# Output stage of an attention kernel: Wo first as one 512-column product, x added on GpSimd, then one folded product per token tile, and the side pieces placed anew

## The chip, the cores and the metric

One NeuronCore of one Trainium2 chip runs the whole kernel. The metric is device time in microseconds (us) for one execution; lower is better. Engine names are those of the profile: PE (TensorE matmul), PEld (TensorE weight load), DVE (VectorE), ACT (ScalarE), POOL (GpSimd), SP (SyncE, which issues the DMAs).

## What is computed

One post-norm transformer layer over 16 sequences of 512 tokens and 128 channels, 16 heads of 8 channels, all in float32:

```python
q, k, v = x @ wq.T, x @ wk.T, x @ wv.T              # per head: 512 x 8
q, k = rope(q), rope(k)
probs = softmax(q @ k.T / sqrt(8))                  # 16 heads, 512 x 512 each
x = layernorm(x + (probs @ v) @ wo.T)
x = layernorm(x + x @ sign(weight).T)
```

## The kernel before

**Tiles.** A batch is one sequence. Activations lie transposed in SBUF, channels on the 128 partitions and 512 tokens along them: `x_all[:, b, :]`. The 16 heads of a batch are taken four at a time, so there are 64 stages, `m = 4 * batch + group`. A stage has 8 steps; a step is one chunk of 128 keys for one pair of heads. The program counts steps with `at`. What repeats repeats every 32 steps, one batch, and I call `at` modulo 32 a **place**, 0 to 31.

**What one step does.** PE makes two score products 20 steps ahead (`scores`, L420, into the ring `r_ps`), from which DVE takes the negated row maxima (L617). The maxima are split into bfloat16 parts on POOL, transposed on PE (L457) and written by DMA as extra rows of the operand. For the current step PE makes two shifted score products (`shifted_scores`, L411, into `t_ps`), ACT takes their exponentials (L537), and four steps later PE multiplies these by the values (`weighted_values`, L434, into `o_ps`, four small products of two passes each).

**The ring.** `r_ps` has four banks (`RING = 4`) that all pieces other than the shifted scores and the weighted values take in turn: scores, transposes of maxima, query and key projections, values and the output. A piece waits until the reader of the piece four uses earlier is done:

```python
if n >= RING:
    last = RING_KINDS[n - RING]
    pe.wait_ge(read[last], RING_BEFORE[n - RING] + (2 if last == "value" else 1))
```

**Side pieces on PE.** Once per batch, each at a fixed place: query projection (place 2) and key projection (4) of a later batch (`projected`, L445), values (10, `values`, L450), output half 0 (22) and half 1 (30) of an earlier batch (`layer_out`, L467 and L468). Transposes of maxima stand at places 0, 8, 16 and 24. ACT copies each result out of the ring at the same place.

**The output stage.** Both layers are folded. The first layernorm's centring and `I + sign(weight)` are linear, and its scale drops into the second one. `w_x` holds [folded weight, centring], 128 x 256, and `w_att` is Wo times `w_x`, made once at the start (L520). For each tile of 128 tokens PE adds two products of 256 columns, `att_n` by `w_att` and `x` by `w_x`:

```python
pe.matmul(out, att_n[:, ts], w_att[...], start=True, stop=False)
mm = pe.matmul(out, x_all[:, b, ts], w_x[...], start=False, stop=True)
```

ACT copies a half (two tiles) to `z` (L567), POOL squares it (L750), DVE sums (L640, places 26 and 2), and POOL scales and leaves `y` (L718 to L727, place 5).

**How `att_n` comes about.** ACT copies the accumulated values out of `o_ps` at places 3 and 19 (`o_sum`, L577; `o_ps` is one bank, and the next group's weighted values wait for this copy). SP writes them to memory (L342), reads the denominators back (L351) and the numerators (L353). DVE takes reciprocals at place 11 (L633). SP writes these (L360) and reads them back spread over the heads (L365). POOL multiplies numerators and reciprocals (L743, place 18).

**Rope.** POOL rotates and splits queries and keys of a later batch in 14 operations (`rotate`, L674 to L689), one per place: 8 to 14 and 16 to 22. They need the projections and a copy with swapped halves that SP makes (L320, place 6). SP then writes the parts to memory (`spread`, L281, six DMAs, place 25), from where a stage's operand is gathered (`gather`, L293, four DMAs, places 6, 14, 22 and 30), each six steps ahead of its first score product.

**What sets the order.** Each engine has one program, written by hand with a loop over `at`; the functions `query_at`, `key_at`, `value_at`, `out_at` and calls of `prepared_at` and `batch_at` fix the places. All DMAs are issued by SP in one program order, so one that waits holds back those behind it.

Of the kernel before, what the change touches and what calls it, by code (L numbers as in the profile page):

```python
# [11 lines left out]
P = 128  # L12
# [76 lines left out]

def out_at(at, half):  # L90
    return batch_at(at, 6 + half, 6)


def ring_uses():

    kinds, before, count = [], [], {}
    for at in range(FIRST, LAST):
# [5 lines left out]
        if maxima_at(at) is not None:  # L103
            here.append("maxima")
        if out_at(at, 0) is not None or out_at(at, 1) is not None:
            here.append("out")
# [22 lines left out]
def body(nc, x_t, wq_t, wk_t, wv_t, wo_t, wf, rope_tab, ident_in, y_out):  # L129
# [8 lines left out]
    with ExitStack() as ctx:  # L138
# [12 lines left out]
        wo_in = sb("wo_in", [P, D])  # L151
# [7 lines left out]
        w_att = sb("w_att", [P, 2, D])  # L159
# [33 lines left out]
        att_n = sb("att_n", [P, SEQ])  # L193
        z = sb("z", [P, TILES, 2, D])
# [36 lines left out]
        v_full = sem("v_full")  # L231
        z_full = sem("z_full")
# [4 lines left out]
        maxima_read = sem("maxima_read")  # L237
        z_read = sem("z_read")
# [13 lines left out]
        att_ready = sem("att_ready")  # L252
        sq_ready = sem("sq_ready")
# [18 lines left out]
        def _(sp):  # L272
# [36 lines left out]
            for dst, src in ((wf_in, wf), (wo_in, wo_t)):  # L309
                sp.dma_start(dst[:, :], src).then_inc(wf_wo_in, 16)  # L310
# [3 lines left out]
            for at in range(FIRST, LAST):  # L314
                if (b := prepared_at(at, -8, 6, -15)) is not None:
# [52 lines left out]
                if (b := prepared_at(at, -5, 1, -2)) is not None:  # L368
# [20 lines left out]
        def _(pe):  # L389
            uses = iter(range(len(RING_KINDS)))  # L390
            t_uses = iter(range(STAGES * STEPS * 2))
            read = {"score": s_read, "qk": qk_read, "value": v_read, "maxima": maxima_read, "out": z_read}
# [30 lines left out]
            def weighted_values(m, c, half):  # L423
                if half == 0:
                    if c == 0:
                        pe.wait_ge(v_staged, m + 1)
                        if m == 0:
                            pe.wait_ge(w_read, 3)
# [56 lines left out]
            for at in range(FIRST, LAST):  # L485
# [6 lines left out]
                if (n := maxima_at(at)) is not None:  # L492
                    if n == 0:
                        pe.wait_ge(setup_g, SETUP_ALL)
                    transposed_maxima(n)
                for half in range(2):
# [20 lines left out]
                if at == -5:  # L517
# [265 lines left out]
```

## Time and profile before

| | us |
|---|---|
| median of 3 runs (lowest, highest) | 786.37 (785.56, 787.02) |
| the profiled execution's own time | 786.87 |
| its span, first to last instruction | 784.9 |
| PE busy | 732.8 (93% of the span) |
| DVE busy | 653.4 (83%) |
| ACT busy | 610.1 (78%) |
| POOL busy | 388.4 (49%) |

The page of the profile gives such totals, the span in 40 slices with the granted clock of TensorE, the chain of waits that ended last, and groups of instructions. The timeline lists instructions in order of time: start, duration, engine, line, operation, output and inputs, how many were merged into the row (x2), and in brackets the idle time of the engine just before with what ended it. A float32 product counts as two instructions. Ends on PE are modelled, so lengths on PE are best read from start to start. SPq rows are DMA issues.

### The profile page before, as it was taken

The numbers are of one execution on the slowest core, as the hardware profiler recorded it, in microseconds if no ns is written. First come the engines' busy times: TensorE is split into PE (matmuls) and PEld (weight loads), VectorE is DVE, ScalarE is ACT, GpSimd is POOL, SyncE is SP. The second block draws the span as 40 slices with busy tenths as digits, with TensorE's granted clock in tenths as the row PEclk, the third lists the DMA queues.
The fourth block names the chain that finished last, engine by engine and source line by source line (L and its number), as shares of the span: only waits on it lengthen the run. The fifth ranks groups of instructions, "written<-read, shape, count | busy, mean of one in ns | idle before, by whom it ended". The sixth has DMA issues, their size and how long they took to land.

```text
span 784.9 us, 18523 instructions
## 1 busy us (share of the span) xinstructions
PE 732.8 (93%) x6670; PEld 244.9 (31%) x6670; DVE 653.4 (83%) x1100; ACT 610.1 (78%) x1202; POOL 388.4 (49%) x676
## 2 busy tenths in 40 slices
PE   3699999999999999999999999999999999999943
PEld 1222233333333333333333333333333333333322
DVE  4499998999899899899899899899989899999200
ACT  0029997988889888888889898888888888888930
POOL 4176254563828365563818365472828455222113
PEclk8559999999999999999999999999999999999985
DMA  5533445353445545353445546353445535332111
GB/s 183 167 98 100 150 113 162 98 178 82 131 126 135 163 122 181 98 161 100 123 127 140 163 108 187 98 157 101 122 139 140 163 101 173 87 85 63 39 44 27
DMA packets 78954, 96.76 MB, mean 123 GB/s; under 512 B 15632, under 2 KB 50192, under 8 KB 78864
## 3 DMA queue, kind: packets, MB, share of 16 engines
q1 hardware_dynamic: 78864, 95.59, 42.8%
q8 instruction: 53, 0.87, 0.4%
q14 instruction: 37, 0.30, 0.1%
HBM read 47.58 MB, written 39.32 MB: 111 GB/s over the span
## 4 chain that ended last, share of the span: by engine, by line
PE 75%; DVE 17%; issue 4%; DMA 1%; POOL 1%; SPq 1%; ACT 0%; POOLq 0%
PE o_ps L434 28%; PE r_ps L420 19%; DVE neg_max L617 15%; PE t_ps L411 11%; PE r_ps L467 4%; PE r_ps L445 4%; PE r_ps L468 4%; PE r_ps L450 2%; DVE den_rcp L633 1%; PE r_ps L457 1%; DMA qk_slot<-qk_scr 0%; DMA qk_scr<-parts 0%; SPq L281 0%; DMA wq<-wq_t 0%; POOL sq L750 0%
## 5 line engine op out<-in xcount | busy, mean ns | idle before, releaser
L617 DVE TENSOR_REDUCE neg_max<-r_ps 128x1 f32<-128x512 f32 x1024 | 621.5, 678 | 73.3 <-PE r_ps L420 68.8
L537 ACT ACTIVATE probs<-t_ps 128x512 f32<-128x512 f32 x1024 | 548.1, 598 | 21.9 <-PE t_ps L411 11.0
L420 PE MATMUL r_ps<-qk_slot 48*128 48x512 bf16 x1024 | 323.4, 392 | 17.6 <-DMA qk_slot<-qk_scr 16.2
L434 PE MATMUL o_ps<-probs,v_slot 128*32 128x256 f32 x4096 | 326.3, 391 | 7.5 <-issue 7.5
L411 PE MATMUL t_ps<-qk_slot 51*128 51x512 bf16 x1024 | 305.0, 383 | 0.2 <-ACT probs L537 0.2
L420 PEld LDWEIGHTS r_ps<-qk_slot 48*128 48x128 bf16 x1024 | 72.6, 94 | 233.7 <-DVE neg_max L617 124.2
L434 PEld LDWEIGHTS o_ps<-probs,v_slot 128*32 128x32 f32 x4096 | 81.5, 108 | 196.4 <-issue 154.2
L697 POOL CAST max_parts<-neg_max 128x16 bf16<-128x16 f32 x64 | 12.6, 196 | 234.0 <-DVE neg_max L617 233.9
L567 ACT COPY z<-r_ps 128x512 f32<-128x512 f32 x32 | 18.7, 585 | 70.2 <-PE r_ps L468 70.2
L411 PEld LDWEIGHTS t_ps<-qk_slot 51*128 51x128 bf16 x1024 | 62.9, 94 | 13.0 <-ACT probs L537 6.6
L750 POOL TENSOR_TENSOR sq<-z 128x512 f32<-128x512 f32 x32 | 33.2, 1039 | 57.1 <-ACT z L567 56.8
L467 PE MATMUL r_ps<-w_att,att_n 128*128 128x256 f32 x128 | 42.9, 418 | 14.8 <-POOL att_n L743 14.8
L640 DVE TENSOR_REDUCE sums<-sq 128x4 f32<-128x512 f32 x32 | 21.6, 675 | 39.0 <-POOL sq L750 39.0
L674 POOL TENSOR_TENSOR rope_a<-qk_raw,cos_sin 128x512 f32<-128x512 f32 x30 | 38.2, 1272 | 13.5 <-ACT qk_raw L549 13.5
L549 ACT COPY qk_raw<-r_ps 128x512 f32<-128x512 f32 x30 | 17.6, 585 | 35.0 <-PE r_ps L445 34.9
L677 POOL TENSOR_TENSOR rope_b<-qk_swap,cos_sin 128x512 f32<-128x512 f32 x30 | 38.2, 1272 | 12.4 <-DMA qk_swap<-qk_raw 12.4
L468 PE MATMUL r_ps<-w_x,x_all 128*128 128x256 f32 x128 | 39.5, 391 | 0.0
L743 POOL TENSOR_TENSOR att_n<-att 128x512 f32<-128x512 f32 x16 | 20.3, 1272 | 38.2 <-DMA att<-rcp_scr 38.2
L679 POOL TENSOR_TENSOR rope_r<-rope_a,rope_b 128x512 f32<-128x512 f32 x30 | 38.0, 1268 | 2.4
L685 POOL TENSOR_TENSOR rope_rest<-rope_r,parts 128x512 f32<-128x512 f32 x30 | 34.7, 1158 | 2.4
L689 POOL TENSOR_TENSOR parts<-rope_rest,parts 128x512 bf16<-128x512 f32 x30 | 34.7, 1157 | 2.3
L467 PEld LDWEIGHTS r_ps<-w_att,att_n 128*128 128x128 f32 x128 | 22.8, 198 | 29.7 <-issue 16.1
(67 smaller groups left out, 353.3 us busy)
## 6 DMA issues: line engine op xcount, KB each, us to landing
qk_slot<-qk_scr SPq DMA_DIRECT2D x256, 128.0 KB, 3.2
qk_scr<-parts SPq DMA_DIRECT2D x32, 384.0 KB, 3.6
qk_scr<-parts SPq DMA_DIRECT2D x32, 256.0 KB, 3.5
o_scr<-o_sum SPq DMA_DIRECT2D x32, 256.0 KB, 2.0
qk_swap<-qk_raw SPq DMA_DIRECT2D x30, 256.0 KB, 3.8
x_all<-x_t SPq DMA_DIRECT2D x16, 256.0 KB, 3.8
qk_scr<-parts SPq DMA_DIRECT2D x32, 128.0 KB, 3.7
att<-o_scr SPq DMA_DIRECT2D x16, 256.0 KB
```

Source lines behind the costliest of these rows:

```text
L411: pe.matmul(t_ps[:, n % T_BANKS, :], qk_slot[rows, m % SLOTS, 1, u, P * c:P * c + P], qk_slot[rows, m % SLOTS, 0, u, :], start=True, stop= ...
L420: pe.matmul(r_ps[:, ring_bank("score"), :], qk_slot[rows, m % SLOTS, 0, u, P * c:P * c + P], qk_slot[rows, m % SLOTS, 1, u, :], start=True ...
L434: mm = pe.matmul(o_ps[32 * j:32 * j + 32, cols], v_slot[:, m % V_SLOTS, c, j, :], probs[:, c, j // 2, j % 2, cols], start=(c == 0 and m % ...
L467: pe.matmul(out, att_n[:, ts], w_att[:, :, :].rearrange("p a d -> p (a d)"), start=True, stop=False)
L468: mm = pe.matmul(out, x_all[:, b, ts], w_x[:, :, :].rearrange("p a d -> p (a d)"), start=False, stop=True)
L537: act.activation(probs[:, c, u, h, :], t_ps[:, n % T_BANKS, :], ACT.Exp, scale=SCALE).then_inc(p_ready, 1)
L617: dve.tensor_reduce(neg_max[:, m % 3, h, u, c:c + 1], r_ps[:, next(score_banks), :], AX.X, ALU.max, negate=True).then_inc(s_read, 1)
L674: op = pool.tensor_tensor(rope_a[:, :], qk_raw[:, b % 2, side, :], cos_sin[:, 0, :], ALU.mult)
L677: op = pool.tensor_tensor(rope_b[:, :], qk_swap[:, b % 2, side, :], cos_sin[:, 1, :], ALU.mult)
L679: op = pool.tensor_tensor(rope_r[:, :], rope_a[:, :], rope_b[:, :], ALU.add)
L685: op = pool.tensor_tensor(rope_rest[:, :], rope_r[:, :], parts[:, side, 0, :], ALU.subtract)
L689: op = pool.tensor_tensor(parts[:, side, 2, :], rope_rest[:, :], parts[:, side, 1, :], ALU.subtract)
```

## The change

- Wo is no longer folded into `w_att`. `wo` is loaded with its rows in the order of `att_n`'s partitions, and one new product per batch, `mixed_heads` (PE, place 20), makes Wo times `att_n` for all 512 tokens, transposed. ACT copies it to `mixed` (place 20), POOL adds x to give `x_mixed` (place 22, one operation of 128x512).
- `layer_out` then has one product per token tile, `x_mixed` by `w_x`: four of 256 columns per batch, not eight. The product for `w_att` at the start and its copy are gone.
- Places move: query 2 to 4, key 4 to 10, values 10 to 14, output halves 22 and 30 to 26 and 30. Swap of halves (SP) 6 to 12, rope (POOL) 8 to 14 and 16 to 22 becomes 14 to 27, `spread` (SP) 25 to 28. Squares (POOL) 24 and 0 become 28 and 0, sums (DVE) 26 and 2 become 30 and 2. `att_n` (POOL, 18) stays.

```diff
 def query_at(at):
-    return prepared_at(at, -8, 2, -19)
+    return prepared_at(at, -8, 4, -19)
 def key_at(at):
-    return prepared_at(at, -8, 4, -17)
+    return prepared_at(at, -7, 2, -17)
 def value_at(at):
-    return prepared_at(at, -7, 2, -15)
+    return prepared_at(at, -7, 6, -15)
+def mixed_at(at):
+    return batch_at(at, 6, 4)
 def out_at(at, half):
-    return batch_at(at, 6 + half, 6)
+    return batch_at(at, 7, 2 + 4 * half)
...
-                if (b := prepared_at(at, -8, 6, -15)) is not None:
+                if (b := prepared_at(at, -7, 4, -15)) is not None:
                     sp.wait_ge(qk_read, b * 2)
...
-                if (b := prepared_at(at, -5, 1, -2)) is not None:
+                if (b := prepared_at(at, -5, 4, -2)) is not None:
                     sp.wait_ge(rope, rope_count(b, 1, ROPE_STEPS))
...
+            def mixed_heads(b):
+                bank = ring_bank("mixed")
+                pe.wait_ge(att_ready, b + 1)
+                pe.matmul(r_ps[:, bank, :], wo[:, :], att_n[:, :], start=True, stop=True).then_inc(mixed_full, 1)
+
             def layer_out(b, half):
                 bank = ring_bank("out")
                 if half == 0:
-                    pe.wait_ge(att_ready, b + 1)
+                    pe.wait_ge(x_mixed_ready, b + 1)
                 for i in range(2):
                     ts = slice(P * (2 * half + i), P * (2 * half + i) + P)
-                    out = r_ps[:, bank, 2 * D * i:2 * D * i + 2 * D]
-                    pe.matmul(out, att_n[:, ts], w_att[:, :, :].rearrange("p a d -> p (a d)"), start=True, stop=False)
-                    mm = pe.matmul(out, x_all[:, b, ts], w_x[:, :, :].rearrange("p a d -> p (a d)"),
-                                   start=False, stop=True)
+                    mm = pe.matmul(r_ps[:, bank, 2 * D * i:2 * D * i + 2 * D], x_mixed[:, ts],
+                                   w_x[:, :, :].rearrange("p a d -> p (a d)"), start=True, stop=True)
...
-                if at == -5:
-                    pe.wait_ge(w_read, 2)
-                    pe.wait_ge(wf_wo_in, 2 * 16)
-                    pe.matmul(o_ps[:, 0:2 * D], wo_in[:, :], w_x[:, :, :].rearrange("p a d -> p (a d)"),
-                              start=True, stop=True).then_inc(w_full, 1)
...
+                if (b := mixed_at(at)) is not None:
+                    act.wait_ge(mixed_full, b + 1)
+                    if b:
+                        act.wait_ge(x_mixed_ready, b)
+                    act.copy(mixed[:, :], r_ps[:, next(mixed_banks), :]).then_inc(mixed_read, 1)
...
-                    if (b := batch_at(at, 7 + half, 2)) is not None:
+                    if (b := batch_at(at, 7 + half, 6 - 4 * half)) is not None:
                         dve.wait_ge(sq_ready, 2 * b + half + 1)
...
-                        if (b := prepared_at(at, -7 + side, step, -16 + side * ROPE_STEPS + step)) is not None:
+                        if (b := prepared_at(at, -7 + (6 + side * ROPE_STEPS + step) // STEPS, (6 + side * ROPE_STEPS + step) % STEPS,
+                                                  -16 + side * ROPE_STEPS + step)) is not None:
                             rotate(b, side, step)
...
                     if b:
-                        pool.wait_ge(z_full, 2 * b)
+                        pool.wait_ge(mixed_full, b)
                     pool.tensor_tensor(att_n[:, :], att[:, 0, :], att[:, 1, :], ALU.mult).then_inc(att_ready, 1)
+                if (b := batch_at(at, 6, 6)) is not None:
+                    pool.wait_ge(mixed_read, b + 1)
+                    if b:
+                        pool.wait_ge(z_full, 2 * b)
+                    pool.tensor_tensor(x_mixed[:, :], mixed[:, :], x_all[:, b, :], ALU.add).then_inc(x_mixed_ready, 1)
```

How this moves instructions, at the places that the prediction speaks of. On PE before, the end of place 21 and the output half at place 22 (L467 and L468 are the products by `w_att` and `w_x`, L420 the scores, L411 the shifted scores, L434 the weighted values):

```order
L434 MATMUL o_ps<-probs,v_slot 32x256 x4
L467 MATMUL r_ps<-w_att,att_n 128x256 [waits att_ready,s_read]
L468 MATMUL r_ps<-w_x,x_all 128x256
L467 MATMUL r_ps<-w_att,att_n 128x256
L468 MATMUL r_ps<-w_x,x_all 128x256
L420 MATMUL r_ps<-qk_slot 128x512 [waits s_read]
```

On PE after, the end of place 19, the new product at place 20 and the rest of that step (scores are now L430, shifted scores L421, weighted values L445):

```order
L445 MATMUL o_ps<-probs,v_slot 32x256 x4
L474 MATMUL r_ps<-att_n,wo 128x512 [waits att_ready,s_read]
L430 MATMUL r_ps<-qk_slot 128x512 [waits s_read,gather_done1]
L421 MATMUL t_ps<-qk_slot 128x512 [waits p_ready] x2
L430 MATMUL r_ps<-qk_slot 128x512 [waits s_read,gather_done1]
L445 MATMUL o_ps<-probs,v_slot 32x256 [waits p_ready,o_read,v_staged]
```

PE now asks for `att_n` (`att_ready`) at place 20 rather than 22, just ahead of the weighted values that wait for ACT's copy of `o_ps` (`o_read`). A folded half at places 26 and 30 is now two products:

```order
L482 MATMUL r_ps<-w_x,x_mixed 128x256 [waits x_mixed_ready,s_read]
L482 MATMUL r_ps<-w_x,x_mixed 128x256
```

On SP, the DMA issues from a batch's `o_sum` write at place 5 to the read of the spread reciprocals at place 15. Before:

```order
L342 DMA o_scr<-o_sum 128x512
L320 DMA qk_swap<-qk_raw 64x1024 x2
L293 DMA qk_slot<-qk_scr 64x1024 x4
L351 DMA den<-o_scr 128x1x64
L353 DMA att<-o_scr 128x1x512
L376 DMA y_out<-y 128x4x128
L327 DMA qk_slot<-max_t 3x8x128 x2
L360 DMA rcp_scr<-den_rcp 128x64
L293 DMA qk_slot<-qk_scr 64x1024 x4
L365 DMA att<-rcp_scr 128x1x512
```

After:

```order
L352 DMA o_scr<-o_sum 128x512
L303 DMA qk_slot<-qk_scr 64x1024 x4
L361 DMA den<-o_scr 128x1x64
L363 DMA att<-o_scr 128x1x512
L386 DMA y_out<-y 128x4x128
L337 DMA qk_slot<-max_t 3x8x128 x2
L330 DMA qk_swap<-qk_raw 64x1024 x2
L370 DMA rcp_scr<-den_rcp 128x64
L303 DMA qk_slot<-qk_scr 64x1024 x4
L375 DMA att<-rcp_scr 128x1x512
```

The swap has moved from ahead of the gather of place 6 to just ahead of the reciprocals' write.

## Rows read from the trace of the kernel before

**Rows 1.** The page: granted clock by slices, the chain by engine, and the gather's landing.

```profile
PEclk8559999999999999999999999999999999999985
...
PE 75%; DVE 17%; issue 4%; DMA 1%; POOL 1%; SPq 1%; ACT 0%; POOLq 0%
...
qk_slot<-qk_scr SPq DMA_DIRECT2D x256, 128.0 KB, 3.2
```

**Rows 2.** Timeline of PE, places 24 of one batch to 20 of the next.

```profile
261.04 0.24 PE L457 MATMUL r_ps<-ident_b,max_parts 128*48 128x128 bf16 x1
...
261.20 0.39 PE L420 MATMUL r_ps<-qk_slot 48*128 48x512 bf16 x1
...
266.75 0.39 PE L420 MATMUL r_ps<-qk_slot 48*128 48x512 bf16 x1
...
268.04 0.70 PE L467 MATMUL r_ps<-w_att,att_n 128*128 128x256 f32 x2
...
269.97 0.39 PE L420 MATMUL r_ps<-qk_slot 48*128 48x512 bf16 x1
...
274.57 1.13 PE L445 MATMUL r_ps<-x_all,wq 128*128 128x512 f32 x2
...
275.63 0.39 PE L420 MATMUL r_ps<-qk_slot 48*128 48x512 bf16 x1
...
286.81 0.39 PE L420 MATMUL r_ps<-qk_slot 48*128 48x512 bf16 x1
...
293.46 0.24 PE L457 MATMUL r_ps<-ident_b,max_parts 128*48 128x128 bf16 x1
...
295.25 0.39 PE L420 MATMUL r_ps<-qk_slot 48*128 48x512 bf16 x1
...
299.58 0.64 PE L434 MATMUL o_ps<-probs,v_slot 128*32 128x256 f32 x8 [0.40 <-issue]
```

**Rows 3.** Timeline of ACT: the copy of `o_ps` at place 19.

```profile
298.89 0.59 ACT L577 COPY o_sum<-o_ps 128x512 f32<-128x512 f32 x1
```

**Rows 4.** Timeline of DVE: the start, places 10 to 19, and the sums after place 26.

```profile
37.05 20.50 DVE L617 TENSOR_REDUCE neg_max<-r_ps 128x1 f32<-128x512 f32 x34 [0.91 <-PE r_ps L420]
...
287.23 2.48 DVE L617 TENSOR_REDUCE neg_max<-r_ps 128x1 f32<-128x512 f32 x4 [0.58 <-PE r_ps L420]
...
289.63 0.54 DVE L633 RECIPROCAL den_rcp<-den 128x64 f32<-128x64 f32 x1
...
290.10 11.98 DVE L617 TENSOR_REDUCE neg_max<-r_ps 128x1 f32<-128x512 f32 x20
...
309.60 0.67 DVE L640 TENSOR_REDUCE sums<-sq 128x4 f32<-128x512 f32 x1
```

**Rows 5.** Timeline of POOL: first rope operation, `att_n` in this batch and two batches earlier.

```profile
210.25 1.28 POOL L743 TENSOR_TENSOR att_n<-att 128x512 f32<-128x512 f32 x1 [2.33 <-DMA att<-rcp_scr]
...
283.54 1.27 POOL L674 TENSOR_TENSOR rope_a<-qk_raw,cos_sin 128x512 f32<-128x512 f32 x1
...
297.56 1.27 POOL L743 TENSOR_TENSOR att_n<-att 128x512 f32<-128x512 f32 x1 [0.89 <-DMA att<-rcp_scr]
```

**Rows 6.** Timeline of SP's issues: gathers at places 6 and 14, reciprocals' read, spread.

```profile
280.89 3.74 SPq L293 DMA_DIRECT2D qk_slot<-qk_scr  x4
...
290.64 2.42 SPq L293 DMA_DIRECT2D qk_slot<-qk_scr  x4
...
293.10 0.66 SPq L365 DMA_DIRECT2D att<-rcp_scr  x1
...
303.44 4.03 SPq L281 DMA_DIRECT2D qk_scr<-parts  x6
```

**Rows 7.** Timeline: the first 512-column projection, and the last batch's output.

```profile
27.61 2.07 PE L445 MATMUL r_ps<-x_all,wq 128*128 128x512 f32 x2
...
768.71 1.26 POOL L743 TENSOR_TENSOR att_n<-att 128x512 f32<-128x512 f32 x1 [11.67 <-DMA att<-rcp_scr]
...
776.62 0.58 ACT L567 COPY z<-r_ps 128x512 f32<-128x512 f32 x1 [2.13 <-PE r_ps L468]
```

More of the change, by code:

```diff
@@ L104, in ring_uses @@
             here.append("maxima")
+        if mixed_at(at) is not None:
+            here.append("mixed")
         if out_at(at, 0) is not None or out_at(at, 1) is not None:
@@ L158, in body @@
         w_x = sb("w_x", [P, 2, D])
-        w_att = sb("w_att", [P, 2, D])
         cos_sin = sb("cos_sin", [P, 2, SEQ])
@@ L193, in body @@
         att_n = sb("att_n", [P, SEQ])
+        mixed = sb("mixed", [P, SEQ])
+        x_mixed = sb("x_mixed", [P, SEQ])
         z = sb("z", [P, TILES, 2, D])
@@ L231, in body @@
         v_full = sem("v_full")
+        mixed_full = sem("mixed_full")
         z_full = sem("z_full")
@@ L237, in body @@
         maxima_read = sem("maxima_read")
+        mixed_read = sem("mixed_read")
         z_read = sem("z_read")
@@ L252, in body @@
         att_ready = sem("att_ready")
+        x_mixed_ready = sem("x_mixed_ready")
         sq_ready = sem("sq_ready")
@@ L308, in _ @@
             sp.dma_start(ident[:, :], ident_in).then_inc(ident_done, 16)
-            for dst, src in ((wf_in, wf), (wo_in, wo_t)):
+            for dst, src in ((wf_in, wf), (wo, wo_rows)):
                 sp.dma_start(dst[:, :], src).then_inc(wf_wo_in, 16)
@@ L391, in _ @@
             t_uses = iter(range(STAGES * STEPS * 2))
-            read = {"score": s_read, "qk": qk_read, "value": v_read, "maxima": maxima_read, "out": z_read}
+            read = {"score": s_read, "qk": qk_read, "value": v_read, "maxima": maxima_read, "mixed": mixed_read, "out": z_read}
             def ring_bank(kind):
@@ L427, in weighted_values @@
                         if m == 0:
-                            pe.wait_ge(w_read, 3)
+                            pe.wait_ge(w_read, 2)
+                            pe.wait_ge(wf_wo_in, 2 * 16)
                         if m % 2 == 0 and m:
@@ L516, in _ @@
                     pe.matmul(o_ps[:, 0:D], w_x[:, 1, :], wf_cen[:, :], start=True, stop=True).then_inc(w_full, 1)
-                if at == -5:
-                    pe.wait_ge(w_read, 2)
-                    pe.wait_ge(wf_wo_in, 2 * 16)
-                    pe.matmul(o_ps[:, 0:2 * D], wo_in[:, :], w_x[:, :, :].rearrange("p a d -> p (a d)"),
-                              start=True, stop=True).then_inc(w_full, 1)
         @block.scalar
         def _(act):
-            qk_banks, value_banks, maxima_banks, out_banks = \
-                ring_banks("qk"), ring_banks("value"), ring_banks("maxima"), ring_banks("out")
+            qk_banks, value_banks, maxima_banks, mixed_banks, out_banks = \
+                ring_banks("qk"), ring_banks("value"), ring_banks("maxima"), ring_banks("mixed"), ring_banks("out")
             t_uses = iter(range(STAGES * STEPS * 2))
@@ L561, in _ @@
                         .then_inc(maxima_read, 1)
+                if (b := mixed_at(at)) is not None:
+                    act.wait_ge(mixed_full, b + 1)
+                    if b:
+                        act.wait_ge(x_mixed_ready, b)
+                    act.copy(mixed[:, :], r_ps[:, next(mixed_banks), :]).then_inc(mixed_read, 1)
                 for half in range(2):
@@ L577, in _ @@
                     act.copy(o_sum[:, j % 2, :], o_ps[:, :]).then_inc(o_read, 1)
-                for n, dst in ((0, wf_cen[:, :]), (1, w_x[:, 0, :]), (2, w_att[:, :, :].rearrange("p a d -> p (a d)"))):
+                for n, dst in ((0, wf_cen[:, :]), (1, w_x[:, 0, :])):
                     if at == -12 + 4 * n:
                         act.wait_ge(w_full, n + 1)
-                        act.copy(dst, o_ps[:, 0:2 * D if n == 2 else D]).then_inc(w_read, 1)
+                        act.copy(dst, o_ps[:, 0:D]).then_inc(w_read, 1)
         @block.vector
@@ L741, in _ @@
                     if b:
+                        pool.wait_ge(mixed_full, b)
+                    pool.tensor_tensor(att_n[:, :], att[:, 0, :], att[:, 1, :], ALU.mult).then_inc(att_ready, 1)
+                if (b := batch_at(at, 6, 6)) is not None:
+                    pool.wait_ge(mixed_read, b + 1)
+                    if b:
                         pool.wait_ge(z_full, 2 * b)
-                    pool.tensor_tensor(att_n[:, :], att[:, 0, :], att[:, 1, :], ALU.mult).then_inc(att_ready, 1)
+                    pool.tensor_tensor(x_mixed[:, :], mixed[:, :], x_all[:, b, :], ALU.add).then_inc(x_mixed_ready, 1)
                 for half in range(2):
-                    if (b := batch_at(at, 7 + half, 0)) is not None:
+                    if (b := batch_at(at, 7 + half, 4 - 4 * half)) is not None:
                         pool.wait_ge(z_read, 2 * b + half + 1)
```

7 lines of the change are left out of this document (4 added, 3 removed).

## The prediction

> **What bounds the kernel now.** I read the chain of waits first: PE holds 75% of it, DVE 17% [rows 1]. The granted clock of PE is at its upper level, 2.4 GHz, from the fourth of 40 slices to the third from last [rows 1]. Then the timeline of PE over one batch, from start to start [rows 2]. From place 10 (286.81) to the transpose of place 16 (293.46) are six bare steps in 6.65 us, 1.108 each. A transpose adds 0.16 (261.04 to 261.20). The query projection adds 1.06 (274.57 to 275.63); the key's has the same shape and the values' as many columns, so I count 1.06 for each. An output half adds 1.93 (268.04 to 269.97). A batch of work is 32 x 1.108 + 4 x 0.16 + 3 x 1.06 + 2 x 1.93 = 43.1 us.
>
> Three gaps lie on top [rows 2]. Place 29 takes 1.29 (266.75 to 268.04): 0.18 too long. Place 16 takes 1.79 with its transpose (293.46 to 295.25) where 1.27 would do: 0.52. At place 20 the weighted values start after 0.40 us of idling. Together 1.10 us per batch, which gives 44.2.
>
> The first two are DVE's [rows 4]. Twenty maxima take 11.98 us, about 0.597 each and 1.195 per step, against PE's 1.108: DVE falls 0.087 behind at every bare step, and the ring lets it lag by only about one step. The reciprocals delay the next maximum by 0.47 (289.63 to 290.10), the sums by 0.6, going by the neighbouring 0.67. A side piece on PE lets DVE catch up: after the values it idled 0.58 and began 0.42 after place 10 (287.23 against 286.81). From there, place 16's second score waits for the eleventh maximum: 287.23 + 11 x 0.597 + 0.47 = 294.27, and the next place came 0.98 after that. With this I count the new order.
>
> The third gap is ACT's copy of the one bank `o_ps`, 298.89 to 299.48 [rows 3]; the weighted values of place 20 started 0.10 later.
>
> **The output pieces.** Two sizes fix the price: 1.06 for 512 columns and 1.93 for 1024 [rows 2], so 0.87 per 512 columns and 0.19 per piece whatever its size. The new Wo product has the query projection's shape, 1.06. Each folded half keeps 512 columns, 1.06. So 3.18 replace 3.86 and 0.68 us go per batch. I count 15 batches (the last is a case of its own): **-10.2 us**. PE is the limit there as long as DVE's 39.9 us per batch (64 x 0.597 + 0.47 + 2 x 0.6) stay below PE's.
>
> "FP8 and Floating Point Precision" in the Trainium skill, section TensorE Precision Notes, says that true FP32 takes four passes through the array. An estimate from it, 512 columns fewer x 4 / 2.4 GHz, is 0.853 us per batch and 12.8 in all, 2.6 more than I take. The difference is the 0.19 of the third piece.
>
> **The spacing.** Large PE pieces stood at places 2, 4, 10, 22, 30, with 12 and 8 steps bare; they will stand at 4, 10, 14, 20, 26, 30, never more than six apart. I walk round the batch. From 10, 14, 20 and 26, with at most six steps each, DVE loses at most 6 x 0.087 = 0.52 plus the 0.47 of the reciprocals and is back before the next piece ends. In particular place 16 starts only two steps after the values, and place 29 follows 26 by three. What is left is the stretch from 30 to 4: the sums now stand right behind place 30. Its third maximum ends 0.42 + 3 x 0.597 + 0.6 = 2.81 after the place starts, the next place comes 0.98 later at 3.79, and PE alone would be there at 3 x 1.108 + 0.16 = 3.48. So 0.31 is lost at place 0, and some 0.08 at place 8, as DVE enters place 4 about 0.2 late. That makes 0.39. The wait for `o_ps` at place 20 vanishes, since ACT copies it while PE makes the Wo product. So 1.10 - 0.39 = 0.71 us go, in the 13 batches that have all the pieces: **-9.2 us**. In the two later ones I count the 0.40 of the `o_ps` copy alone: **-0.8 us**.
>
> **The new product's wait.** PE will ask for `att_n` two places earlier, and everything behind it on PE is held while it waits. Now `att_n` ends at 297.56 + 1.27 = 298.83, 12.02 after place 10's start; POOL had waited 0.89 for the DMA [rows 5], whose issue at 293.10 came when the gather's four issues were through [rows 6]. The new PE is at the product after ten steps, the values and a transpose: 10 x 1.108 + 1.06 + 0.16 = 12.3 us. That leaves 0.3 us, less a wake-up of some 0.1. Two batches earlier POOL waited 2.33, not 0.89 [rows 5]: such a batch will cost PE 1.2 us. POOL itself isn't late: its rope starts about 4 us after place 10, behind the split at place 13, and five operations of at most 1.3 us [rows 5] come before `att_n`. I take 0.15 us per batch in 13 batches, **+2.0 us**. The ends are nothing, and 1.3 us in each (below).
>
> **The last batch.** Nothing covers its output. From the end of `att_n` (769.97) to ACT's last copy (776.62) go 6.65 us for eight products [rows 7], in a slice at half clock [rows 1]. Afterwards come the Wo product at half clock (2.07, as the first projection took), ACT's copy 0.59 [rows 3], the add, a POOL operation like `att_n`, 1.27, some 0.4 of handing over, and four products, 3.4, half of 6.65 rounded up as the clock will hardly rise: 7.75. **+1.1 us**.
>
> **At no cost.** The product for `w_att` at the start went beside 34 maxima in 20.50 us without a break [rows 4], so DVE sets the pace there; without that cover it would bring 1.2 us. The copy on ACT falls into the time when PE makes the Wo product. The add on POOL (1.27) follows at place 22, four steps before place 26 needs it. The gather, swap and spread are the same DMAs in a new order.
>
> **Sum.** -10.2 - 9.2 - 0.8 + 2.0 + 1.1 = -17.1 us. The profiled execution took 786.87 (span 784.9), so 769.8; the median of the runs is 0.5 below that execution, hence **769.3 us**.
>
> **Rivals.**
> *No wait at all.* DVE is never late and `att_n` always ready: 2.0 + 13 x 0.39 = 7.1 us better, **762.2**. For it: the even spacing; against it: two sums within four places, and the row with 2.33.
> *DVE keeps the gaps.* The spacing does not do what it says, because DVE's debt is only moved to other places: 9.2 + 0.8 come back, **779.3**. For it: 1.195 against 1.108 in every step; against it: DVE idled 0.58 behind a side piece.
> *`att_n` comes late every time.* The swap now stands just ahead of the reciprocals' write. Right behind the swap the gather's issues took 3.74 us instead of 2.42 [rows 6]; if that happens to the gather of place 14, the read of the reciprocals goes out 1.3 later and PE waits 1.1 in each of 13 batches, 14.3 instead of 2.0: **781.6**. Against it: in between are some 2 us and the reciprocals.
> "DMA: Bandwidth & Descriptors" in the Trainium skill, section "Two DMAs through the same engine are not ordered", says that descriptors of one queue start in order, which would put the reciprocals behind the swap; the slow gather agrees with that, and this rival is what it would come to.
> *The gather of place 30 comes late, and the kernel gets slower.* The spread now ends later: from the first rope operation to the spread's issue went 19.9 us (283.54 to 303.44) [rows 5, 6]. Counted from place 10, rope starts at 4 and takes 19.9 plus the add, less one split, some 0.3 more: 24.2. The spread's issues take 4.03 and the gather's 2.42 [rows 6], and the last, issued 0.6 before, lands after 3.2 [rows 1]: 33.2. PE needs it at place 4, 26 steps and the pieces between: 26 x 1.108 + 5 x 1.06 + 0.48 + 0.31 = 34.9. The reserve of 1.7 us decides. Three us late would eat the whole gain (13 x 1.3); at four it is 13 x 2.3 = 30 us, **799**. Against it: POOL is busy less than half the time, and its order is free of new waits apart from the copy by ACT.
>
> **How the numbers follow.** Chances: the forecast 0.55, no wait 0.17, DVE keeps the gaps 0.11, `att_n` late 0.12, gather late 0.05. The range from 761 to 779 takes in the forecast with its bounds, the first rival and most of the second; the last two lie outside, about 0.2. A measurement of this kernel can tell about 0.2% (1.6 us) from no change. All cases but the last are faster; I leave a little for mixtures of the last two: faster 0.90, same 0.04, slower 0.06.
>
> **What would show it.** A batch on PE should take about 43 us instead of 44.4. Steps stay at 1.108, the Wo product and each half at 1.06; the 0.40 at place 20 and the gap at place 16 are gone; about 0.3 stands at place 0. The wait of the Wo product for `att_n` should be well below 1 us in most batches. POOL's wait for the reciprocals' DMA stays, as they still come through the same queue. The prediction is wrong if PE idles ahead of the product or at place 4 in each batch, if maxima become slower than 0.597 beside POOL's add, or if the last batch costs over 3 us more.

## Result and profile after the change

| | before | after |
|---|---|---|
| median of 4 runs each, side by side (lowest, highest) | 785.96 us (785.02, 787.02) | 773.45 us (770.35, 774.92) |
| ratio, 95% interval | | 0.9835 (0.9801 to 0.987) |
| the profiled execution's own time, span | 786.87, 784.9 | 774.21, 772.2 |

The kernel became faster by 12.5 us; the forecast was 17.1. The page of the changed kernel, the same lines as [rows 1] and the totals ahead of them:

```profile
PE 722.0 (94%) x6572; PEld 221.7 (29%) x6572; DVE 653.8 (85%) x1100; ACT 617.7 (80%) x1217; POOL 406.8 (53%) x692
...
PEclk9558999999999999999999999999999999999975
...
PE 78%; DVE 9%; issue 4%; DMA 3%; POOL 2%; SPq 2%; POOLq 0%; ACT 0%; DVEq 0%
...
qk_slot<-qk_scr SPq DMA_DIRECT2D x256, 128.0 KB, 3.3
```

DVE's share of the chain fell from 17% to 9%, while its busy time stayed: PE waits less often for a maximum. DMA rose from 1% to 3%. Two digits of the clock line differ at the start: the fourth slice is 8, not 9, and the first is 9, not 8.

The timeline of PE over one batch, places 24 to 20, to be read from start to start like [rows 2] (L430 scores, L445 weighted values, L456 query and key, L461 values, L468 transposes, L474 the new product, L482 the folded halves):

```profile
260.62 1.13 PE L482 MATMUL r_ps<-w_x,x_mixed 128*128 128x256 f32 x4
261.68 0.39 PE L430 MATMUL r_ps<-qk_slot 48*128 48x512 bf16 x1
...
269.39 0.24 PE L468 MATMUL r_ps<-ident_b,max_parts 128*48 128x128 bf16 x1
269.56 0.39 PE L430 MATMUL r_ps<-qk_slot 48*128 48x512 bf16 x1
...
270.14 0.39 PE L430 MATMUL r_ps<-qk_slot 48*128 48x512 bf16 x1
...
271.02 0.39 PE L430 MATMUL r_ps<-qk_slot 48*128 48x512 bf16 x1
...
291.08 0.24 PE L468 MATMUL r_ps<-ident_b,max_parts 128*48 128x128 bf16 x1
...
292.36 0.39 PE L430 MATMUL r_ps<-qk_slot 48*128 48x512 bf16 x1
...
295.12 0.64 PE L445 MATMUL o_ps<-probs,v_slot 128*32 128x256 f32 x8
295.69 1.13 PE L474 MATMUL r_ps<-att_n,wo 128*128 128x512 f32 x2
296.75 0.39 PE L430 MATMUL r_ps<-qk_slot 48*128 48x512 bf16 x1
...
297.28 0.64 PE L445 MATMUL o_ps<-probs,v_slot 128*32 128x256 f32 x8
```

A folded half costs 1.06 (260.62 to 261.68), and so does the new product (295.69 to 296.75). Place 16 takes 1.28 with its transpose (291.08 to 292.36) where [rows 2] had 1.79. At place 0 the second score starts 0.58 after the first (269.56 to 270.14), as it waits for a maximum behind the sums: the place takes 1.46 beyond its transpose. At place 20 the weighted values follow their score, as elsewhere, without the 0.40 of idling.

In the batch shown the product waits for nothing. In the batch before it (first fence: PE; second: POOL in both batches) it does:

```profile
251.47 0.64 PE L445 MATMUL o_ps<-probs,v_slot 128*32 128x256 f32 x8
252.77 0.67 PE L474 MATMUL r_ps<-att_n,wo 128*128 128x512 f32 x1 [0.66 <-POOL att_n L760]
```

```profile
251.35 1.27 POOL L760 TENSOR_TENSOR att_n<-att 128x512 f32<-128x512 f32 x1 [1.73 <-DMA att<-rcp_scr]
...
294.11 1.28 POOL L760 TENSOR_TENSOR att_n<-att 128x512 f32<-128x512 f32 x1 [0.89 <-DMA att<-rcp_scr]
```

From the last weighted values to the product go 1.30 us here (251.47 to 252.77), 0.57 without a wait (295.12 to 295.69): 0.73 lost. Measured this way in each of the first 15 batches (numbered from 0), the waits are 0, 0.13, 0.72, 0.73, 0, 0, 0.39, 0, 0, 0.39, 0, 0, 0.77, 0.94 and 0.63: 4.7 us. The waits of PE, before and after (us in total, times, longest; the last batch's long one is the 14.8 and the 14.6):

```profile
PE r_ps L467 <- POOL att_n L743: 14.8, 1, 14.8
PE o_ps L434 <- issue: 7.5, 18, 0.6
```

```profile
PE r_ps L474 <- POOL att_n L760: 18.0, 6, 14.6
PE r_ps L430 <- DMA qk_slot<-qk_scr: 15.3, 1, 15.3
...
PE o_ps L445 <- issue: 0.8, 2, 0.4
```

The 18 idle times ahead of the weighted values are 2, and the product's five listed waits stand in their place (two more, of 0.3, are listed as waits for DVE, whose maximum came last there). The gather is waited for once, at the start: the one of place 30 is never late.

The last batch, from the timeline:

```profile
754.50 1.26 POOL L760 TENSOR_TENSOR att_n<-att 128x512 f32<-128x512 f32 x1 [11.45 <-DMA att<-rcp_scr]
755.90 2.05 PE L474 MATMUL r_ps<-att_n,wo 128*128 128x512 f32 x2 [14.56 <-POOL att_n L760]
757.99 0.59 ACT L577 COPY mixed<-r_ps 128x512 f32<-128x512 f32 x1 [15.99 <-PE r_ps L474]
758.65 1.26 POOL L765 TENSOR_TENSOR x_mixed<-mixed,x_all 128x512 f32<-128x512 f32 x1 [2.89 <-ACT mixed L577]
760.06 3.75 PE L482 MATMUL r_ps<-w_x,x_mixed 128*128 128x256 f32 x8 [2.11 <-POOL x_mixed L765]
...
763.85 0.59 ACT L583 COPY z<-r_ps 128x512 f32<-128x512 f32 x1 [1.12 <-PE r_ps L482]
```

From the end of `att_n` (755.76) to the end of ACT's last copy (764.44) are 8.68 us, against 7.23 before (769.97 to 777.20 [rows 7]): 1.45 more. As `att_n` ended 0.2 sooner after the last step (17.45 instead of 17.67), the end of the span lies 1.2 later by it.

Last, the start. The busy time of the engines in stretches of 2 us, with the granted clock after POOL's column, before and after:

```profile
58.00:60.00 2.00, 1.85 (x10) 0.55 (x10) 1.17 (x2) 1.71 (x4) 0.00 (x0) 0.76 0.87 291
60.00:62.00 2.00, 2.00 (x14) 0.41 (x14) 1.93 (x5) 1.93 (x5) 0.47 (x3) 1.00 0.05 15
```

```profile
62.00:64.00 2.00, 2.00 (x16) 0.34 (x12) 1.38 (x3) 1.09 (x2) 0.00 (x0) 0.50 0.51 140
64.00:66.00 2.00, 2.00 (x24) 0.56 (x24) 1.45 (x4) 1.31 (x3) 0.00 (x0) 0.92 0.32 85
```

Before, the clock went to its upper level, to stay there until the last batch, at 58.95, now at 64.32, and steps 4 and 5 took 1.98 us each instead of 1.11. PE reached step 20 at 82.20 instead of 80.17: 2.0 us were lost before any batch had its output made. This is one profile of each kernel.

### The profile page after: what moved, and what is told of

It reads as the page before. It is cut to its first block, busy times and chain, and to the rows that moved or that the text cites. A ratio compares the mean times of both kernels' runs of the same rounds, so it can differ in the third digit from the quotient of the medians.

```text
span 772.2 us, 18404 instructions
## 1 busy us (share of the span) xinstructions
PE 722.0 (94%) x6572; PEld 221.7 (29%) x6572; DVE 653.8 (85%) x1100; ACT 617.7 (80%) x1217; POOL 406.8 (53%) x692
## 4 chain that ended last, share of the span: by engine, by line
PE 78%; DVE 9%; issue 4%; DMA 3%; POOL 2%; SPq 2%; POOLq 0%; ACT 0%; DVEq 0%
PE o_ps L445 32%; PE r_ps L430 19%; PE t_ps L421 13%; DVE neg_max L633 8%; PE r_ps L482 5%; PE r_ps L456 4%; PE r_ps L474 2%; PE r_ps L461 2%; DMA att<-rcp_scr 2%; SPq L303 1%; PE r_ps L468 1%; POOL att_n L760 1%; DVE sums L656 0%; DMA qk_slot<-qk_scr 0%; DMA qk_scr<-parts 0%
## 5 line engine op out<-in xcount | busy, mean ns | idle before, releaser
L430 PE MATMUL r_ps<-qk_slot 48*128 48x512 bf16 x1024 | 324.3, 394 | 16.3 <-DMA qk_slot<-qk_scr 15.3
L445 PE MATMUL o_ps<-probs,v_slot 128*32 128x256 f32 x4096 | 327.2, 392 | 0.8 <-issue 0.8
L421 PE MATMUL t_ps<-qk_slot 51*128 51x512 bf16 x1024 | 307.5, 385 | 0.0
L430 PEld LDWEIGHTS r_ps<-qk_slot 48*128 48x128 bf16 x1024 | 72.2, 94 | 238.1 <-DVE neg_max L633 139.3
L445 PEld LDWEIGHTS o_ps<-probs,v_slot 128*32 128x32 f32 x4096 | 81.1, 108 | 190.6 <-issue 152.9
L421 PEld LDWEIGHTS t_ps<-qk_slot 51*128 51x128 bf16 x1024 | 63.0, 94 | 13.8 <-ACT probs L548 6.3
L482 PE MATMUL r_ps<-w_x,x_mixed 128*128 128x256 f32 x128 | 37.7, 420 | 2.1 <-POOL x_mixed L765 2.1
L474 PE MATMUL r_ps<-att_n,wo 128*128 128x512 f32 x32 | 18.7, 667 | 18.7 <-POOL att_n L760 18.0
L577 ACT COPY mixed<-r_ps 128x512 f32<-128x512 f32 x16 | 9.4, 587 | 24.1 <-PE r_ps L474 24.1
```

The costliest lines, as they stand in the source:

```text
L421: pe.matmul(t_ps[:, n % T_BANKS, :], qk_slot[rows, m % SLOTS, 1, u, P * c:P * c + P], qk_slot[rows, m % SLOTS, 0, u, :], start=True, stop= ...
L430: pe.matmul(r_ps[:, ring_bank("score"), :], qk_slot[rows, m % SLOTS, 0, u, P * c:P * c + P], qk_slot[rows, m % SLOTS, 1, u, :], start=True ...
L445: mm = pe.matmul(o_ps[32 * j:32 * j + 32, cols], v_slot[:, m % V_SLOTS, c, j, :], probs[:, c, j // 2, j % 2, cols], start=(c == 0 and m % ...
L474: pe.matmul(r_ps[:, bank, :], wo[:, :], att_n[:, :], start=True, stop=True).then_inc(mixed_full, 1)
L482: mm = pe.matmul(r_ps[:, bank, 2 * D * i:2 * D * i + 2 * D], x_mixed[:, ts], w_x[:, :, :].rearrange("p a d -> p (a d)"), start=True, stop= ...
```

## Experiments

The question was where 4.4 of the 17.1 us went: into the wait for `att_n` (4.7 instead of 2.0), the start (2.0), or losses that I had put at nothing. The rivals were that the new places do nothing by themselves, and that DVE keeps its gaps. Below, "excess" is what the steps of a batch take over 32 bare steps of 1.108, a mean over 12 batches (steps 36 to 420), from PE's starts: 8.95 us before, 7.70 after. Each ratio is to the kernel before, run on the same chip.

**The new places alone**, all of them (the lines below are part of the edit), with the old eight output products and the old product at the start (against the kernel before):

```diff
-    return prepared_at(at, -8, 2, -19)
+    return prepared_at(at, -8, 4, -19)
...
-    return prepared_at(at, -7, 2, -15)
+    return prepared_at(at, -7, 6, -15)
...
-    return batch_at(at, 6 + half, 6)
+    return batch_at(at, 7, 2 + 4 * half)
...
-                    if (b := batch_at(at, 7 + half, 2)) is not None:
+                    if (b := batch_at(at, 7 + half, 6 - 4 * half)) is not None:
...
```

> The old products (two per token tile, w_att made at the start) at the new places. The pieces keep their price (two halves of 1.93 us). If the walk round the batch is right, the 0.52 us at place 16 and the 0.18 at place 29 go, the 0.40 at place 20 stays because no product covers the copy of o_ps, and 0.3 to 0.4 appears at places 0 and 8: 0.3 us less per batch, about 4 us in 13 batches; against that, PE's clock comes up late at the start as in the changed kernel, +2 us: about 784 us against 786. Rival, the places bring most of the gain by themselves: under 779. Rival, the places only move DVE's debt: 788.

Measured: 784.22 us, ratio 0.9978 (0.9968 to 0.9988). The excess is 8.66. The gaps of places 16 and 29 are gone, but 0.36 appears at place 0 and 0.47 stays at place 20, where the row of the weighted values has the same idling as [rows 2]:

```profile
292.72 0.24 PE L457 MATMUL r_ps<-ident_b,max_parts 128*48 128x128 bf16 x1
...
294.00 0.39 PE L420 MATMUL r_ps<-qk_slot 48*128 48x512 bf16 x1
...
298.33 0.64 PE L434 MATMUL o_ps<-probs,v_slot 128*32 128x256 f32 x8 [0.40 <-issue]
```

So the spacing does what the order promised (1.28 from the transpose of place 16 to the next place) but is worth 0.29 per batch by itself: the 0.4 of `o_ps` belongs to the product. The 2 us at the start that the expectation counted in didn't appear: with the new places of query and key the clock rose at 60.93, and step 20 came at 80.74.

**The new products alone**, with the queries, keys, values, rope, swap and spread back at their old places, and the output halves and sums at their new ones (against the changed kernel):

```diff
-    return prepared_at(at, -8, 4, -19)
+    return prepared_at(at, -8, 2, -19)
...
-    return prepared_at(at, -7, 6, -15)
+    return prepared_at(at, -7, 2, -15)
...
```

> The new product, the add and the folded halves (places 20, 22, 26 and 30), with query, key, values, rope, swap and spread at their old places. Pieces: 0.68 us less in 15 batches, 10.2. The gap of 0.52 at place 16 stays, 0.40 at place 20 goes, 0.3 appears at place 0. The values stand ahead of the reciprocals now, so PE is at the product only 11.8 us after place 10 began, not 12.3, and att_n is ready at 12.1 or later: 0.5 us of waiting per batch, +6. The last batch costs +1.2. Together about 780 us. Rival, the places brought nothing: 773, as the changed kernel. Rival, all of the gain hangs on the places: 786.

Measured: 784.71 us, 0.9977 (0.9966 to 0.9988), some 5 us worse than I expected. The excess is 8.61. The halves cost 1.06 each and the 0.4 of `o_ps` is gone, but place 16 keeps its gap and the product now waits 0.63 in an average batch, against 0.18 in the changed kernel:

```profile
293.50 0.24 PE L468 MATMUL r_ps<-ident_b,max_parts 128*48 128x128 bf16 x1
...
295.29 0.39 PE L430 MATMUL r_ps<-qk_slot 48*128 48x512 bf16 x1
...
298.04 0.64 PE L445 MATMUL o_ps<-probs,v_slot 128*32 128x256 f32 x8
298.88 1.10 PE L474 MATMUL r_ps<-att_n,wo 128*128 128x512 f32 x2 [0.20 <-POOL att_n L759]
```

The reason is in what PE does between the reciprocals (place 11) and the product (20). With the values at place 14, PE spends 1.09 us there that it doesn't spend when they stand at 10; the gap at place 16 gives 0.51 of it back. PE asks 0.58 sooner (11.83 us after place 10's start, not 12.41), and the wait grew by 0.45. This is most of why the two parts gain about 2 us each and together 12.5: the moved values are cover for the new wait. Per batch the parts gain 0.29 and 0.34, together 1.25: of the 0.62 over, 0.45 is this wait. The other 0.17 or so is the net loss at places 0 and 29 (0.36 lost, 0.18 won), which each part has by itself, as the new places of halves and sums are in both.

**The read of the reciprocals ahead of the gather of place 14**, to make `att_n` earlier:

```diff
-                if (b := batch_at(at, 5, 7)) is not None:
+                if (b := batch_at(at, 5, 5)) is not None:
```

> The changed kernel with one DMA moved: SP issues the read of the spread reciprocals right after their write, ahead of the gather of place 14, not behind it. In the changed kernel PE waited for att_n in 8 of 15 batches, 4.5 us in all. If the wait comes from the issue being behind the gather, att_n comes about 1 us earlier and nearly all 4.5 us go: about 769 us, and the row of the product shows no idle time in the middle batches. Rival, the transfer itself is slow because other transfers share the queue: att_n comes no earlier, 773.

Measured: 772.12 us, 0.9811 (0.9797 to 0.9826): too little to tell from the change itself. In ordinary batches `att_n` came some 0.5 earlier, but those had next to no wait. The waits of batches 2 and 13 went, those of batches 3, 6, 9 and 12 stayed (0.39, 1.12, 0.43, 0.65), and batch 14 has 1.08: 3.7 us in all, 1.0 less. In batches 3, 6, 9 and 12 the read is now held up not by the gather but by the write of the reciprocals, which lands late. The views of DMA in the changed kernel, from the reciprocals on, show the late write for batch 3 (242.5 to 247.5) and batch 4 (286 to 291); the last column of the second row is the write's time from issue to landing:

```profile
q8 instruction: 1, 0.02, 1.6%
...
rcp_scr<-den_rcp SPq DMA_DIRECT2D x1, 32.0 KB, 3.2
```

```profile
q1 hardware_dynamic: 524, 0.82, 68.2%
...
rcp_scr<-den_rcp SPq DMA_DIRECT2D x1, 32.0 KB, 1.8
```

In batch 3 one packet of queue q8 (16 KB of instructions) is under way as the write is, and the write takes 3.2 us instead of 1.8. In batch 4 the list of queues has q1 alone. Among the first 13 batches such packets start 1.3 to 2.5 us after the reciprocals do in batches 2, 3, 6, 9 and 12, just the five with a wait over 0.13. In these five the gather's four issues are slow too (2.79 to 3.63 us, 2.38 to 2.40 in the others), so in the changed kernel the read behind them goes out late as well. The other traces agree: in the ten profiles with the reciprocals at place 11, batches 0 to 12, the 79 writes with no packet of instructions under way landed after 1.46 to 1.83 us, 50 of the 51 others after 1.86 to 3.45.

**The reciprocals one place earlier as well** (place 10), with the early read, and nothing else:

```diff
-                if (b := batch_at(at, 5, 7)) is not None:
+                if (b := batch_at(at, 5, 5)) is not None:
...
-                if (b := batch_at(at, 5, 3)) is not None:
+                if (b := batch_at(at, 5, 2)) is not None:
```

> The changed kernel with the wait for att_n alone taken away as far as it goes: the reciprocals behind place 10 instead of 11 and their read ahead of the gather of place 14; the sums, the start and the last batch stay as changed. In the changed kernel PE waited 4.7 us for att_n in all; in the kernel with everything at once 0.8 us were left. If that wait is the term that I took too small, about 4 us go, 769.5 against 773.5, and a batch without instruction fetch takes 43.0 us. Rival, the time is taken elsewhere and the waits only stood beside it: 772 or more.

Measured: 768.88 us, 0.977 (0.9756 to 0.9785). The waits are gone but for one of 0.16, the list of waits has only the last batch's, and 4.6 us went from the median:

```profile
PE r_ps L474 <- POOL att_n L760: 14.2, 1, 14.2
```

So the wait for `att_n` costs what its sum said, and nothing else took its place. The write of the reciprocals, though issued 1.2 earlier, landed no sooner in ordinary batches: it now took 3.0 us (below, at "`att_n` late every time"). Counted from place 10's start it landed 0.9 to 1.3 us sooner than with the early read alone in the late batches 3, 9 and 12; in batch 6 it took 4.4, and that batch has the 0.16. The early reciprocals by themselves weren't tried.

**The product one place later** (21, the add at 23):

```diff
-    return batch_at(at, 6, 4)
+    return batch_at(at, 6, 5)
...
-                if (b := batch_at(at, 6, 6)) is not None:
+                if (b := batch_at(at, 6, 7)) is not None:
```

> The changed kernel with the Wo product one place later (21, the add at 23). PE then asks for att_n 1.1 us later, so nearly all of the 4.5 us of waiting go; but nothing covers ACT's copy of o_ps at place 20 any more, and 0.4 to 0.5 us per batch come back in 15 batches, 6 to 7 us. Net 2 to 3 us more than the changed kernel: about 776. Rival, the copy is hidden anyway now that DVE no longer holds PE up: 769. Rival, att_n's wait was no loss because DVE needed the time: 779 or more.

Measured: 778.01 us, 0.9892 (0.9878 to 0.9905): slower than the changed kernel by 4.6. In the first 15 batches the product doesn't wait, but the weighted values of place 20 do, as before the change:

```profile
PE r_ps L474 <- POOL att_n L760: 14.6, 1, 14.6
PE o_ps L445 <- issue: 7.1, 17, 0.6
```

The product at place 20 is therefore worth the 0.47 that ACT's copy of `o_ps` costs in each batch, more than its own wait. Besides, the output half of place 26 took 0.09 longer per batch, with the add one place later.

**The sums apart**: behind places 1 and 8, normalising at place 11, `y` written at place 15:

```diff
-                    if (b := batch_at(at, 7 + half, 6 - 4 * half)) is not None:
+                    if (b := batch_at(at, 8 + half, 1 - half)) is not None:
...
-                if (b := batch_at(at, 8, 5)) is not None:
+                if (b := batch_at(at, 9, 3)) is not None:
...
-                if (b := batch_at(at, 9, 0)) is not None:
+                if (b := batch_at(at, 9, 7)) is not None:
```

> The changed kernel with DVE's two sums moved from behind places 30 and 2 to behind places 1 and 8 (POOL's scaling to place 11, the output's DMA to place 15). In the changed kernel place 0 took 0.36 us too long in each batch and place 8 0.09, which I put down to the sums standing right behind place 30. By the walk round the batch the sums fit behind 1 and 8 without making PE wait: both excesses go, 0.45 us in 13 batches, 5.9 us less: about 767.5 us against 773.5. Rival, DVE's debt of 0.087 per step makes the gap, wherever the sums stand: it comes back at places 2 to 4 or 10, 773.

Measured: 770.93 us, 0.9811 (0.9794 to 0.9829): 2.5 us less than the changed kernel where 5.9 were expected, and by the time alone too little to tell from it. The 0.36 and the 0.08 at places 0 and 8 are gone altogether, so they were the sums'. But the waits for `att_n` went up to 9.7 us. The write of `y` now follows right behind the read of the reciprocals; whether it is that which delays the read was not tried.

**The first query and key at steps 2 and 4**, as before the change, to see whether the start is theirs:

```diff
 def query_at(at):
+    if at in (2, 4):
+        return 2 if at == 2 else None
...
 def key_at(at):
+    if at in (4, 10):
+        return 2 if at == 4 else None
```

> The changed kernel, but the first query and key projections inside the loop (batch 2) stand at steps 2 and 4 as in the kernel before, not 4 and 10. In the changed kernel the granted clock of PE stayed at half until 64 us, before until 59 us, and step 16 was reached 2.1 us later. If the two projections that PE now lacks in steps 2 to 4 are the reason, the clock rises at 59 to 60 us again, step 36 comes about 2 us earlier: about 771.5 us. Rival, the reason is the product for w_att that is gone from the start: the clock still rises at 64 us, 773.

Measured: 772.35 us, 0.9819 (0.9805 to 0.9834). The clock rose at 61.70, step 20 came at 81.00. **The start's product put back**, its result unused, was the other suspect:

```diff
+                if at == -5:
+                    pe.wait_ge(w_read, 2)
+                    pe.wait_ge(wf_wo_in, 2 * 16)
+                    pe.matmul(o_ps[:, 0:2 * D], wo[:, :], w_x[:, :, :].rearrange("p a d -> p (a d)"), start=True, stop=True)
```

> The changed kernel with one more product on PE at step -5, of the size of the one that the change took away (its result is not used). PE's clock rose at 64.3, 63.9, 64.1 and 60.7 us in four kernels with the changed start, at 59.0, 60.4, 60.9 and 61.0 in the kernel before (twice) and in those that keep its product or its query at step 2. If the missing product makes the late rise, it comes by 61.5 us and about 1.5 us go: 772. Rival, the places of query and key make it, or chance: 64 us in the profile and 773.5.

Measured: 772.28 us, 0.9822 (0.9809 to 0.9835), clock up at 61.42, step 20 at 80.82. Both are within the noise of the change's own time. **The kernel before once more**, to see how much the rise varies:

> The kernel before once more, for the time at which the granted clock of PE rises for good: 58.95 us in its first profile, 64.32 in that of the changed kernel. If the rise belongs to the program, it is within 1 us of 59 again. If it differs from run to run whatever the program, it may lie anywhere from 58 to 65.

It rose at 60.39, step 20 at 80.39 (786.01 us). With the change's start unaltered the rise came at 64.32, 63.89 (early read), 64.10 (product at 21), 66.21 (reciprocals early) and 60.68 (sums apart): later in four of five profiles. One profile each can't settle which part of the start does it.

**All of it together**: early read, early reciprocals, sums apart, first query and key as before, and the last batch's product, copy and add in two halves:

```diff
+def pieces(b):
+    return [slice(0, SEQ)] if b < BATCH - 1 else [slice(0, SEQ // 2), slice(SEQ // 2, SEQ)]
...
-                pe.matmul(r_ps[:, bank, :], wo[:, :], att_n[:, :], start=True, stop=True).then_inc(mixed_full, 1)
+                for n, cols in enumerate(pieces(b)):
+                    if n:
+                        pe.wait_ge(o_read, STAGES // 2)
+                    pe.matmul(o_ps[:, cols] if n else r_ps[:, bank, cols], wo[:, :], att_n[:, cols],
+                              start=True, stop=True).then_inc(mixed_full, 1)
...
```

> All that the runs point to at once: the sums behind places 1 and 8; the read of the reciprocals ahead of the gather, the reciprocals themselves behind place 10, not 11; the first query and key at steps 2 and 4; and for the last batch alone the Wo product, its copy and the add in two halves, the second in the bank of o_ps. Of 773.5 us go 5.9 for places 0 and 8, 4 for the waits for att_n, 1.2 at the start and 1.9 in the last batch: about 760.5. Rival, the gains overlap (DVE's waits absorb those of PE): 765.

Measured: 760.92 us, 0.9675 (0.9662 to 0.9688): it beats both kernels. The excess is 7.12, of which the pieces are 7.07; the waits come to 0.8 us in all. In the last batch the halves overlap:

```profile
744.71 1.19 PE L485 MATMUL r_ps<-att_n,wo 128*128 128x256 f32 x2 [13.93 <-POOL att_n L774]
...
746.51 1.46 POOL L780 TENSOR_TENSOR x_mixed<-mixed,x_all 128x256 f32<-128x256 f32 x2 [1.94 <-ACT mixed L591]
...
747.38 3.75 PE L494 MATMUL r_ps<-w_x,x_mixed 128*128 128x256 f32 x8 [0.62 <-POOL x_mixed L780]
```

From the product's start to the folded ones are 2.67 us (744.71 to 747.38), against 4.16 in the changed kernel (755.90 to 760.06): 1.49 less, as much as the 1.45 that the last batch had cost.

## Why the prediction held, and where its sum was off

The time lay within the range, 4.2 us above the forecast. Two terms came out worse than forecast, the wait for `att_n` by 2.7 us and the start by 2.0; the gaps gave 0.7 more than forecast, which hid a part of it.

| term | predicted | in the profiles |
|---|---|---|
| pieces | -10.2 | -10.2 (0.68 x 15) |
| gaps, 13 batches | -9.2 | -9.9 (1.20 to 0.44 per batch, 0.76 x 13) |
| `o_ps` in the two later batches | -0.8 | -0.8 (steps 452 to 511, less pieces and waits; not the copy by itself) |
| wait for `att_n` | +2.0 | +4.7 |
| last batch | +1.1 | +1.2 at the end of the span |
| start | 0 | +2.0 (one profile each) |
| sum | -17.1 | -13.0 (spans: -12.7) |

**Pieces.** The steps stayed at 1.108 and each piece of 512 columns took 1.06, the values 1.09. The estimate from "FP8 and Floating Point Precision" in the Trainium skill, section TensorE Precision Notes, 0.853 per batch, was too high by 0.17: four passes price the columns, but a third piece brings its own 0.19.

**Spacing.** DVE's debt came out where it was counted: nothing at places 16 and 29, 0.36 at place 0 (0.31 forecast), 0.08 at place 8. That the first of these hangs on the sums was shown by moving them. The rival that DVE keeps its gaps is out, and the `o_ps` copy is covered by the product and by nothing else, as the product at place 21 showed.

**The wait for `att_n`: the mis-sized term.** I took 0.15 in 13 batches. It was 3.1 us in those 13 (0.24 each) and 1.6 in the next two, which I had left out. The step that failed is "in 13 batches": in batches 13 and 14 there are no later values to project, and from step 492 on, ahead of batch 14's product at step 500, there are no scores either. PE asks 8.46 and 6.53 us after the reciprocals end, not 8.97 to 9.05 as in the first 13, and `att_n` ends 9.19 and 6.94 after them; the wait is 0.94 and 0.63. My reserve of 12.3 us contained the values' 1.06, which end two batches before the output does. In the first 13 the picture was right, a small reserve in usual batches and single late ones, but not its size: by the 1.2 that I took from the row with 2.33 [rows 5], 0.15 per batch stands for one or two late batches, and there were five, of 0.39 to 0.77. Taking the waits away gave 4.6 us, so term and cause hold; the packets of instructions stand beside each late batch in the trace, but they weren't moved by themselves, so that they delay the write is argued, not shown.

**`att_n` late every time** didn't come. The swap is ahead of the reciprocals' write, but the gather behind it was issued at its old pace; SP's issues in the changed kernel, places 12 to 15:

```profile
284.06 1.18 SPq L330 DMA_DIRECT2D qk_swap<-qk_raw  x2
286.74 0.33 SPq L370 DMA_DIRECT2D rcp_scr<-den_rcp  x1
287.17 2.38 SPq L303 DMA_DIRECT2D qk_slot<-qk_scr  x4
289.60 0.67 SPq L375 DMA_DIRECT2D att<-rcp_scr  x1
```

2.38, not the 3.74 that it took right behind the swap [rows 6]. That row was of an unusual batch, with packets of instructions under way; in most batches the gather right behind the swap took 2.9, so the rival was priced too high: 0.5 later, not 1.3. Still, the swap does delay the write. Its median from issue to landing, in the kernel before, the changed one and the one with the early reciprocals (with the new places alone it is 1.8, with the new products alone, the swap at its old place, 1.5):

```profile
rcp_scr<-den_rcp SPq DMA_DIRECT2D x16, 32.0 KB, 1.5
```

```profile
rcp_scr<-den_rcp SPq DMA_DIRECT2D x16, 32.0 KB, 1.8
```

```profile
rcp_scr<-den_rcp SPq DMA_DIRECT2D x16, 32.0 KB, 3.0
```

In ordinary batches of the last two the write lands 0.2 us after the swap has landed, whether it was issued 1.5 or 0.3 behind it. In the changed kernel this costs nothing, since the gather's issues take longer than the 1.8. The rule of order in "DMA: Bandwidth & Descriptors" of the Trainium skill ("Two DMAs through the same engine are not ordered") is not contradicted. **The late gather** did not come either: the only wait for one is at the start.

**The last batch** took 1.45 more instead of 1.1: the folded products ran at the lower clock throughout, as assumed, but took 3.75, not 3.4, and the handing over from PE to ACT, POOL and back cost what was counted. **The start** is what I had at nothing: I named DVE as the cover for the dropped product, and asked nothing of the moved query and key while the clock was still low. Steps 4 and 5 at the lower clock took 0.87 longer each. Why the clock rose later stays open; in the second profile of the kernel before it rose 1.4 later than in the first, with the same instructions.

## What to carry to other kernels

When a product is moved ahead of a wait, list what the waiting engine does between the event that starts the chain and the place where it asks, batch by batch, the last ones included: a side piece in that stretch is cover, and where it ends the wait begins. Two changes that each gain little can be worth far more together when one is the cover of the other, so test them apart before dropping either. A chain of small DMAs with a reserve below its own scatter is better started earlier at its head: here the earlier tail alone took away 1.0 of 4.7 us of waiting, tail and head together all but 0.15.

## What was not expected of the hardware

- A small write of 32 KB landed after 1.8 us in most batches and after 3.2 in batch 3, while a 16 KB packet of instructions was under way; of the first 13 batches, the five with such a packet at that point are the five late ones. The page counts 53 such packets in the run.
- The clock's rise at the start came between 58.95 and 66.21 us in twelve profiles of kernels with nearly the same start. PE was busy for all of 62 to 64 us at the lower level in the changed kernel, as it was at the upper level in the kernel before in 60 to 62.
- Moving the product by one place, with the same work, cost 4.6 us: its value was less in its own time than in what it covered.
- The write of the reciprocals landed 0.2 us behind the larger DMA issued ahead of it, with 1.5 us between the issues and with 0.3: issuing it 1.2 earlier gained nothing in ordinary batches.
